# Q, K and attention's output turned by transposing transfers instead of TensorE, with fewer constant transfers and another order of the first chunks

## What was changed

The nine constants are packed into two tensors, `small` (identity, Hadamard, decays) and `tables` (rotary), each loaded by one transfer. The RMS weight is now loaded as rows with the masks. Q and K of a chunk are each turned by one transposing transfer into `qkT`, and attention's output by one into `OT`, all on SyncE's queue. The output's RMS weight is multiplied on VectorE from PSUM before the turn (`keep_o`); ScalarE's copies of `pT` and `pO` are gone. Loads of x from the tenth on, the second load of x and the stores of `xp` are issued by ScalarE. TensorE starts with K of three chunks and then V of these three. The PSUM banks of `pX`, `pS`, `pO`, `pg`, `pl` are renumbered.

```diff
+        def turn_qk(i):                                  # sync_program
+            g, m = i // 8, i % 8
+            if i:
+                e.wait_ge(s("scored"), i)
+                e.wait_ge(s("q_decayed"), i)
+            e.wait_ge(s("rotated"), turn_own(g, m, 0) + 1)
+            e.wait_ge(s("proj_act"), SCALAR_READ[own(g, m, 0)])
+            e.dma_start_transpose(out=qkT[:, 512:1024].rearrange("p (h t) -> p h t", h=4), in_=ktok[m % 2][:, :]
+                                  ).then_inc(s("qk_placed"), 16)
+            e.wait_ge(s("rotated"), turn_own(g, m, 1) + 1)
+            e.wait_ge(s("proj_act"), SCALAR_READ[own(g, m, 2)])
+            e.dma_start_transpose(out=qkT[:, 0:512].rearrange("p (h t) -> p h t", h=4), in_=qtok[:, :]
+                                  ).then_inc(s("qk_placed"), 16)
+        def turn_o(i):
+            e.wait_ge(s("o_copied"), i + 1)
+            at = i * 512
+            e.dma_start_transpose(out=OT[:, at:at + 512].rearrange("p (h t) -> p h t", h=4), in_=otok[:, :]
+                                  ).then_inc(s("o_placed"), 16)
...
+            for m in range(8):
+                if m >= 1:
+                    turn_qk(8 * g + m - 1)
+                if m >= 2:
+                    turn_o(8 * g + m - 2)
...
         def score(i):                                    # tensor_program
-            e.wait_ge(s("qk_placed"), i + 1)
+            e.wait_ge(s("qk_placed"), 32 * (i + 1))
...
-        e.wait_ge(s("consts_landed"), 16 * 9)
+        e.wait_ge(s("small_landed"), 16)
         turn_normed("ln1", 0, xn[0])
+        turn_normed("ln1", 1, xn[1])
+        e.wait_ge(s("wk_landed"), 64)
+        for p in range(3):
+            e.wait_ge(s("ln1_placed"), 2 * (p + 1))
+            project(ahead(0, p, 0), lambda k: xlna[:, of_chunk(k, p)], WK[0])
+            if p == 0:
+                turn_normed("ln1", 2, xn[0])
+        e.wait_ge(s("wv_landed"), 64)
+        for p in range(3):
+            project(ahead(0, p, 1), lambda k: xlna[:, of_chunk(k, p)], WV[0])
+            if p == 0:
+                turn_normed("ln1", 3, xn[1])
+            else:
+                add_to_state(0, p - 1)
...
-        for dst, src in ((idents, id_h), (cosp, cosp_h), (sinp, sinp_h), (kds, kd_h), (r128s, r128_h),
-                         (cosm, cosm_h), (sinm, sinm_h), (rmsc, rmsc_h), (H128s, H128_h)):
-            e.dma_start(out=dst[:, :], in_=src.ap()).then_inc(s("consts_landed"), 16)
+        e.dma_start(out=small[:, :], in_=small_h.ap()).then_inc(s("small_landed"), 16)
+        e.dma_start(out=tables[:, :], in_=tables_h.ap()).then_inc(s("tables_landed"), 16)
...
+        def keep_o(i):                                   # vector_program
             g, m = i // 8, i % 8
+            e.wait_ge(s("o_mm"), i + 1)
+            if i:
+                e.wait_ge(s("o_placed"), 16 * i)
+            e.bn_stats(omom[:, 24 * m + 6 * g:24 * m + 6 * g + 6], pO[:, :])
+            e.tensor_mul(otok[:, :], pO[:, :], rmss[:, :]).then_inc(s("o_copied"), 1)
```

More of the change, by code:

```diff
@@ L65, in host_constants @@
     H128 = np.where(_popcount_parity(i[:, None] & i[None, :]) == 0, 1.0, -1.0)
+    identity = np.eye(128).astype(ml_dtypes.bfloat16).view(np.float32)
+    hadamard = H128.astype(ml_dtypes.bfloat16).view(np.float32)
     return {
-        "cosm": cosm, "sinm": sinm, "cosp": cosp, "sinp": sinp,
+        "tables": np.ascontiguousarray(np.concatenate([cosm, sinm, cosp, sinp], axis=1)),
         "dmask": dmask.astype(np.float32), "qdec": qdec.astype(np.float32),
-        "kd": kd.astype(np.float32), "r128": r128.astype(np.float32),
-        "H128": H128.astype(ml_dtypes.bfloat16), "identity": np.eye(128).astype(ml_dtypes.bfloat16),
+        "small": np.ascontiguousarray(np.concatenate(
+            [identity, hadamard, kd.astype(np.float32), r128.astype(np.float32)], axis=1)),
     }
@@ L181, in ahead @@
 def ahead(g, p, kind):
+    if g == 0 and p < 3:
+        return p + 3 * kind
     return 40 * g + 2 * p + kind
@@ L198, in evacuation_counts @@
             by_vector += [1, 1]
-            by_scalar += [1, 0]
+            by_scalar += [1, 0] if g or p > 2 else [1, 1] if p == 0 else [1, 0] if p == 1 else [0, 0]
         for m in range(8):
@@ L233, in build_program @@
     w2_h = nc.dram_tensor("w2_t", [4, 32, 128, 1024], F32, kind="ExternalInput")
[L234 to L238, removed]
+    tables_h = nc.dram_tensor("tables", [128, 1024], F32, kind="ExternalInput")
+    small_h = nc.dram_tensor("small", [128, 160], F32, kind="ExternalInput")
+    rmsr_h = nc.dram_tensor("rms_rows", [4, 128, 512], F32, kind="ExternalInput")
     dm_h = nc.dram_tensor("dmask", [4, 128, 512], F32, kind="ExternalInput")
     qd_h = nc.dram_tensor("qdec", [4, 128, 512], F32, kind="ExternalInput")
[L241 to L244, removed]
     out_h = nc.dram_tensor("out", [T, D], F32, kind="ExternalOutput")
@@ L271, in build_program @@
     xn = [place(f"xn{i}", D, BF16, 57344 + 4096 * i) for i in range(2)]
-    cosm, sinm, cosp, sinp = [place(n, 256, F32, 163840 + 1024 * i) for i, n in enumerate(("cosm_s", "sinm_s", "cosp_s", "sinp_s"))]
+    tables = place("tables_s", 1024, F32, 163840)
+    cosm, sinm, cosp, sinp = [tables[:, 256 * i:256 * (i + 1)] for i in range(4)]
     ktok = [place(f"ktok{i}", 512, BF16, 184320 + 1024 * i) for i in range(2)]
@@ L286, in build_program @@
     qds = place("qds", 512, F32, 205824)
[L287 to L301, removed]
+    small = place("small_s", 160, F32, 209920)
+    idents, H128s = small[:, 0:64].bitcast(BF16), small[:, 64:128].bitcast(BF16)
+    kds, r128s = small[:, 128:144], small[:, 144:160]
+    rmss = place("rmss", 512, F32, 207872)
+    eps_sb = place("eps_sb", 1, F32, 210624)
+    mom = [place(f"mom{i}", 24, F32, 210688 + 96 * i) for i in range(2)]
+    mv = [place(f"mv{i}", 2, F32, 210880 + 32 * i) for i in range(2)]
+    lg = [place(f"lg{i}", 1, F32, 210944 + 32 * i) for i in range(2)]
+    rstd = [place(f"rstd{i}", 1, F32, 211008 + 32 * i) for i in range(2)]
+    omom = place("omom", 24 * NTC, F32, 211072)
+    omv = place("omv", 2 * NTC, F32, 211840)
+    oms = place("oms", NTC, F32, 211904)
+    olg = place("olg", NTC, F32, 211936)
+    orstd = place("orstd", NTC, F32, 211968)
     xs = [place(f"xs{i}", D, F32, at) for i, at in enumerate((167936, 131072, 139264, 147456))]
@@ L317, in build_program @@
     pA = bank("pA", 512, F32, 3)
[L318 to L324, removed]
+    pS = bank("pS", 512, F32, 6)
+    pO = bank("pO", 512, F32, 7)
+    pX = [bank(f"pX{i}", 1024, BF16, 4 + i) for i in range(2)]
+    pg = [bank("pg0", T, F32, 6), bank("pg1", T, F32, 2)]
+    pl = [bank("pl0", T, F32, 0), bank("pl1", T, F32, 4)]
     p8 = [bank(f"p8_{i}", 512, F32, i) for i in range(8)]
@@ L372, in load_tables @@
                 e.wait_ge(s("q_decayed"), 8 * g)
+                e.wait_ge(s("o_copied"), 8 * g)
             e.dma_start(out=dms[:, :], in_=dm_h.ap()[g]).then_inc(s("masks_landed"), 16)
             e.dma_start(out=qds[:, :], in_=qd_h.ap()[g]).then_inc(s("masks_landed"), 16)
-        for n in range(16):
+            e.dma_start(out=rmss[:, :], in_=rmsr_h.ap()[g]).then_inc(s("masks_landed"), 16)
+        def turn_qk(i):
[16 more added lines that the diff above has]
+                                  ).then_inc(s("o_placed"), 16)
+        for n in range(10):
             load_x(n)
@@ L379, in sync_program @@
                 load_tables(0)
[L380 to L401, removed]
+        for g in range(4):
+            if g:
+                turn_qk(8 * g - 1)
+                turn_o(8 * g - 2)
+                turn_o(8 * g - 1)
+                load_tables(g)
+            for m in range(8):
[3 more added lines that the diff above has]
+                    turn_o(8 * g + m - 2)
+        turn_qk(31)
+        turn_o(30)
+        turn_o(31)
         for gi in range(128):
@@ L463, in carry @@
                              ).then_inc(s("state_decayed"), 1)
+        e.wait_ge(s("small_landed"), 16)
+        e.wait_ge(s("tables_landed"), 16)
         for c in range(4):
@@ L478, in gpsimd_program @@
                 elif g and p == 1:
-                    e.wait_ge(s("qk_turned"), 8 * g)
+                    e.wait_ge(s("qk_placed"), 32 * 8 * g)
                 elif g:
                     e.wait_ge(s("state_mm"), 15 * g)
+                    e.wait_ge(s("qk_placed"), 32 * (8 * g - 1))
                 rotate(turn_ahead(g, p), ahead(g, p, 0), ktok[p % 2])
-                if p:
+                if p == 2 and g == 0:
+                    carry(0, 0)
+                    carry(0, 1)
+                elif p and (g or p > 2):
                     carry(g, p - 1)
@@ L489, in gpsimd_program @@
                 e.wait_ge(s("state_mm"), 15 * g + 8 + m - 1)
+                if m >= 2:
+                    e.wait_ge(s("qk_placed"), 32 * (8 * g + m - 1))
                 rotate(turn_own(g, m, 0), own(g, m, 0), ktok[m % 2])
@@ L493, in gpsimd_program @@
                 if 8 * g + m:
-                    e.wait_ge(s("qk_turned"), 8 * g + m)
```

(155 more changed lines are left out.)

## The computation

```python
x = x + attn(layernorm(x), Wq, Wk, Wv, Wo, rms_w)
x = x + ffn(layernorm(x), W1, W2, W3)

# attn: q, k, v = h @ Wq, h @ Wk, h @ Wv; 16 heads of 128; rotary on q and k
def step(kv, qkv):                     # over chunks of 128 tokens
    inter  = (qi * q_decay) @ kv
    scores = (qi @ ki.T) * dmask
    intra  = scores @ vi
    kv_new = r_C * kv + (ki * k_decay).T @ vi
    return kv_new, inter + intra
# attn returns rms_norm(out, rms_w) @ Wo
# ffn: fwht(silu(x @ W1.T) * (x @ W3.T)) @ W2.T
```

## Baseline

| what | value |
|---|---|
| time, median of 3 (lowest to highest) | 2174.97 us (2174.65 to 2176.09) |
| profiled execution's own time | 2176.15 us |
| span of the slowest core | 2174.6 us |
| TensorE (PE) busy | 2105.1 us, 97% |
| VectorE (DVE), ScalarE (ACT), GpSimd (POOL) busy | 38%, 13%, 12% |
| chain that ended last | PE 93%, DMA 3%, DVE 2% |
| TensorE busy in 0 to 52 us, in 150 to 200 us | 4.83 us, 44.91 us |
| transfer engines' busy share in 0 to 52 us, in 200 to 700 us | 0.81, 0.34 |

### One profiled run, no edit

The page is one execution under the profiler, slowest core; times in us unless marked ns, Lnnn a source line. Parts: engine busy times, 40 slices in busy tenths (PEclk is TensorE's granted clock), DMA queues, the critical chain, the costliest instruction groups (busy, mean ns, idle before and its releaser), DMA issues.

```text
span 2174.6 us, 28732 instructions; the slowest of 8 cores (2169.5 to 2174.6 us)
## 1 busy us (share of the span) xinstructions
PE 2105.1 (97%) x10736; PEld 992.8 (46%) x10736; DVE 817.6 (38%) x1305; ACT 288.0 (13%) x434; POOL 261.4 (12%) x476
## 2 busy tenths in 40 slices
PE   1999999999999999999999999999999989999999
PEld 0555445455455444444444444444444434444444
DVE  1665334334245431121322134422322592343442
ACT  0333112022022121111111111111111000000000
POOL 0222232322331000000000000000000000000000
PEclk9999999999999999999999999999999999999999
DMA  7751430521445435444444444444444564666672
GB/s 166 184 139 37 77 50 1 88 40 30 78 72 143 142 101 114 71 77 72 75 78 70 76 76 71 77 74 72 78 71 75 173 193 114 199 176 208 170 211 78
DMA packets 62486, 222.68 MB, mean 102 GB/s; under 512 B 7568, under 2 KB 8080, under 8 KB 58256
## 3 DMA queue, kind: packets, MB, share of 16 engines
q0 software_dynamic: 27648, 100.68, 28.2%
q1 hardware_dynamic: 24192, 102.77, 15.4%
q10 hardware_dynamic: 10512, 17.40, 3.0%
HBM read 304.70 MB, written 16.78 MB: 148 GB/s over the span
## 4 chain that ended last, share of the span: by engine, by line
PE 93%; DMA 3%; DVE 2%; issue 1%; ACT 1%; ACTq 0%; DVEq 0%; SPq 0%
PE pP L518 29%; PE pl L709 20%; PE pg L700 20%; PE p L716 19%; DMA H128s<-H 2%; PE pX L527 1%; DMA w2land<-w_t 1%; PE pg L687 1%; PE pg L688 1%; PE pA L585 1%; DVE mom L886 0%; DMA xland<-x 0%; PE pg L664 0%; PE pl L670 0%; PE pO L561 0%
## 5 line engine op out<-in xcount | busy, mean ns | idle before, releaser
L700 PE MATMUL pg<-xln,wb 128*128 128x512 bf16 x2016 | 445.4, 379 | 0.0
L709 PE MATMUL pl<-xln,wb 128*128 128x512 bf16 x2016 | 445.4, 379 | 0.0
L716 PE MATMUL p<-wb,hid 128*128 128x512 bf16 x1856 | 406.1, 381 | 9.5 <-DVE xln L1086 5.4
L1097 DVE TENSOR_TENSOR htmp<-gsil,pl 128x1024 bf16<-128x1024 bf16 x64 | 78.2, 1221 | 655.7 <-PE pl L709 643.7
L700 PEld LDWEIGHTS pg<-xln,wb 128*128 128x128 bf16 x2016 | 197.3, 98 | 237.9
L709 PEld LDWEIGHTS pl<-xln,wb 128*128 128x128 bf16 x2016 | 197.3, 98 | 237.9
L716 PEld LDWEIGHTS p<-wb,hid 128*128 128x128 bf16 x1856 | 181.7, 98 | 232.8 <-issue 17.5
L863 ACT ACTIVATE gsil<-pg 128x1024 bf16<-128x1024 f32 x64 | 65.6, 1024 | 771.4 <-PE pg L700 771.4
L1085 DVE TENSOR_TENSOR wb<-w2land 128x512 bf16<-128x512 f32 x128 | 88.4, 690 | 179.5 <-PE p L716 162.4
L1067 DVE TENSOR_TENSOR hid<-hid 128x1024 bf16<-128x1024 bf16 x160 | 110.3, 689 | 9.7 <-ACT hid L855 0.2
L1068 DVE TENSOR_TENSOR hid<-hid 128x1024 bf16<-128x1024 bf16 x160 | 109.6, 685 | 0.0
(11 more groups left out here) (108 smaller groups left out, 1792.9 us busy)
## 6 DMA issues: line engine op xcount, KB each, us to landing
wb<-w_t POOLq DMA_DIRECT2D x128, 512.0 KB, 5.2
w2land<-w_t SPq DMA_DIRECT2D x128, 512.0 KB, 4.5
xland<-xa SPq DMA_DIRECT2D x8, 1024.0 KB, 7.1
xland<-x SPq DMA_DIRECT2D x8, 1024.0 KB, 5.6
xs<-x SPq DMA_DIRECT2D x8, 1024.0 KB, 8.2
xp_s<-xs SPq DMA_DIRECT2D x8, 1024.0 KB, 5.4
xlna<-wo_t POOLq DMA_DIRECT2D x8, 512.0 KB, 7.2
xln<-xp_s ACTq DMA_DIRECT2D x16, 256.0 KB, 17.1
```

Source lines behind the costliest of these rows:

```text
L700: mm = e.matmul(pg[par][:, HALF[half]], wb1[par][:, k * 128:(k + 1) * 128], xln[:, col(k, half)], start=(k == 0), stop=(k == 15))
L709: mm = e.matmul(pl[par][:, HALF[half]], wb3[par][:, k * 128:(k + 1) * 128], xln[:, col(k, half)], start=(k == 0), stop=(k == 15))
L716: return e.matmul(p8[tc][:, :], hid[:, hs:hs + 128], w2_tile(mblk, d, p), start=(at == 0), stop=(at == 63))
L1097: e.tensor_mul(htmp[par][:, :], gsil[par][:, :], pl[par][:, :]).then_inc(s("gated"), 1)
```

## On the chip

Change in run time: -0.85%.

| | before | after |
|---|---|---|
| time, median (lowest to highest) | 2175.22 us (2174.65 to 2176.09) | 2157.13 us (2154.49 to 2158.5) |
| ratio, 95% interval | | 0.9915 [0.9899, 0.9931] |
| span of the slowest core (all cores) | 2174.6 us (2169.5 to 2174.6) | 2156.3 us (2144.9 to 2156.3) |
| PE busy | 2105.1 us | 2087.0 us |

The change saves 18.1 us, half of the 35 us forecast. Executions in which one half of the chip ran at a lower clock are left out of all comparisons; where the profiled one was such, only cores of the other half are quoted.

What follows compares the result with a forecast made beforehand. TensorE, busy for 97% of the span, was taken as the bound. Savings of 15 (start), 21 (transposes) and 5 us (wait) sum to 41 us; with 6 us allowed for stalls, 2140 us was predicted, range 2118 to 2185 us.

Steps and rivals of the forecast that it cites:

- the start: Kernel start, TensorE waiting for the last constant: K of three chunks runs before V's weights land; at most about 20 us, counted 15.
- The turns: 384 TensorE transposes of Q, K and attention's output go: 21 us, plus 5 us of LayerNorm turns' waits.
- the stalls: Transposing transfer between rotated Q and the scores: 6 us allowed for TensorE's waits.
- the vanished wait for the output's copy: LayerNorm turns waiting for the copy of attention's output: this wait goes, 5.1 us.
- way to the other side: Q's packets queue between a weight piece's: about 2.5 us late in each of 32 chunks, 80 us, about 2214 us; slower 0.18.
- the 5 us that the prediction had found free: Between rotated Q and the scores: two projections, 7 us, less some 2 us of rotation, cover the transposing transfer.
- The lower clock: Start, gap before V: a clock that cools there lowers the gain from at most about 20 us to 15.

## Looking back

### Why the prediction was right in its direction and half wrong in its size

**The main cause.** The change saves 18.1 us (2175.22 to 2157.13 us): 8.4 from the start and the other 10 from TensorE's turns. The turns would have given about 26; some 16 are lost because transposing transfers of Q land late where weight pieces or loads of x were issued beside them. With these loads issued some 4 us later, behind K's rotation, and nothing else changed, the kernel took 2140.1 to 2141.8 us, and TensorE's waits for Q, 10.7 to 17.0 us on the eight cores, fell to zero on those looked at.

**The turns: right, 26 us as forecast, but only without the stalls.** The prediction took 21 us for 384 TensorE transposes, from 0.22 us for four products on the chain and not from the 37 us of busy time, and 5 us for the vanished wait for the output's copy. With the loads out of the way each of groups 2 to 4 went from 152.2 to about 146.8 us: 96 transposes, 5.4 us, 56 ns each. The busy time per transpose, 97 ns, would have made it 9.3. The own chunks of group 1 went from 106.8 to 95.4 us: of these 11.4 us some 4.5 are their 80 transposes at the same price, 5.1 are that wait, and 1.8 were not traced. The output projection gave 0.9 us for its 16. Together these stages shortened by 28.5 us on that core; by the times of the kernels (2175.2 to about 2141 us, less the start's 8.4) it is some 26.

**The stalls: the term that was mis-sized.** The prediction allowed 6 us for stalls; they cost 17.0 us of waiting on the slowest core, and 16 us of time by the kernel with the loads moved. The prediction had the mechanism, small packets between those of a weight piece, as its way to the other side, and put it in all 32 chunks at 2.5 us. It strikes six of 32, and there for up to 6.1 us. With no load beside it a transfer of Q is done in 2.5 us, half of the 5 us that the prediction had found free. Issued at the same moment as one piece Q took 5.6 to 5.8 us in groups 2 and 3; beside a piece and a load of x in group 1 up to 8.9; beside two pieces in group 4, 10.7. One transfer of Q is 544 packets in the changed kernel's trace, and a piece of weights is 144; while both move they take turns, 90 packets of each from 128.5 to 130.5 us in the first wait. The Trainium skill, "DMA: Bandwidth & Descriptors", section "Queues, rings and completion order", says that each transfer engine goes round the queues it has work for, a packet at a time. By that rule the transfer with most packets ends last, and the trace agrees: Q landed at 594.8 us, the two pieces at 591.5 and 594.6. That is not the whole delay: in this longest wait no packet of Q moved for the first 3.1 us after its issue, where a lone one's first moves after 1.1 us. What held it back is open. From the piece of the third own chunk on GpSimd's other work pushes the issue 2.4 us behind that of Q, when Q is nearly through: this is why the wait is rare. Only in group 1 a load of x, issued 1.0 us ahead of Q, takes the piece's place, and three of the six waits lie there.

**And a wait costs more than its length.** Busy time and granted clock behind the 6.1 us wait, in the changed kernel (stretch us, length, PE, PEld, DVE, ACT and POOL busy with counts, then the clock, the transfer share and GB/s):

```profile
595.00:601.20 6.20, 6.18 (x22) 2.61 (x23) 1.89 (x3) 0.00 (x0) 0.00 (x0) 0.60 0.10 21
```

The granted clock averages 0.60 of full here: 0.50, the lower of its two levels (1.2 and 2.4 GHz), up to 599.5 us, and back at the upper one before the stretch ends. The next projection takes 5.86 us instead of 3.62. That adds 2.2 us to this wait.

**The start: 8 us, not 15, the other term that was mis-sized.** The prediction held that the transfer engines carry the same bytes as before, so that V starts at 40 to 45 us. V's weights landed at 53.7 us; before, the last of them was there by 45.6 us. Two things the prediction passed over: the diff puts GpSimd's wait for the constants ahead of its weight loads, so they are issued at 14.2 us instead of 1.6; and VectorE, no longer held by the constants, frees x buffers early, so six chunks of x instead of four go out beside the weights in the first 60 us. The first is not what counts: with the weights issued at once V's landed at 48.8 us, still later than before, and the kernel took 2157.84 us. That the two further chunks of x are what delays them was not tested alone. The lower clock, for which the prediction took some 5 us off, did not strike V: its first projection took 3.61 us. The gain left is the order of work, three K projections done before V's weights land: V then stands 10.3 us ahead (54.0 us, and 49.0 + 15.3 = 64.3 us in the kernel before), and 2.3 us of that are lost again by the first own chunk, most in waits of the next chunks.

**The time.** 2140 us was forecast, in a range of 2118 to 2185 us, as the likeliest case; 2157 came. The missing 17 us are 7 of the start (8 instead of 15) and some 10 of stalls (16 instead of 6), while the turns came out as forecast.

### What to carry to other kernels

When work is moved from a full engine to a transfer, price the transfer alone and beside the largest load that can be issued with it, and look up in the trace which loads those are: here 2.5 us alone fitted a 5 us gap, and 10.7 us beside two weight pieces did not. Moving these loads a few us, behind the next step on their own engines, brought back some 16 us. For matmuls that are removed, count what the chain shows for them, not their busy time: here 56 ns each, not 97.

### What the runs showed of the hardware that was not expected

- A transposing transfer of 128x512 bf16, 128 KB within on-chip memory, takes 2.5 us from issue to landing with no load beside it, and 1.17 us of its issuing queue's time. The Trainium skill, "Advanced Engine Details and Errata", section "X-Bar Transpose (TRN2)", calls such transfers as fast as regular ones. By these numbers a lone one moves about 52 GB/s. Its packets pass in about 1.0 us of the 2.5, so its fixed time counts most. No plain transfer of that size and place was timed here.
- After a single wait of TensorE of 6.1 us the granted clock of the following 6.2 us averaged 0.60, and one projection took 5.86 us instead of 3.62.
- With the transfer engines busy nearly all the time over the first 50 us, issuing 4 MB of weights 12.7 us earlier moved the landing of the last by 4.8 us, and the time not measurably (2157.84 beside 2157.13 us).
